# A linear recurrence, norm and gated FFN on eight cores: first loads, joint, tail and GpSimd's sums in another order

### Which function is being tuned?

```python
x = u                                                  # (4, 4096, 1024)
lam = sigmoid(einsum('btd,nd->btn', u, Wl) + bl)       # N = 256
Bu = einsum('btd,nd->btn', u, Wb)
h_t = lam_t * h_(t-1) + Bu_t                           # along T
x = layernorm(x + einsum('btn,dn->btd', H, Wc) + u * Dp)
gate, up = x @ (w_gate / 127).T, x @ (w_up / 127).T    # hidden 3072
h = silu(gate) * up
return layernorm(x + h @ (w_down / 127).T)
```

### What does the change do?

TensorE gets 14 matmuls on a tile of zeros ahead of the first, and ScalarE one sigmoid; the last chunk of the first segment goes bank by bank. In n = 0 ScalarE's copies out of PSUM stand ahead of the variances and three of the norms; the last segment's transposes move from s = 10 to 13 to s = 12, 13 and the next quad's 0, 1. In n = 2 `hid_hi(n - 1, 5)` stands behind two copies, and `xl_t` goes in four parts. GpSimd's first sums of n = 1 wait for the last norm of the first layer, its down sums of n = 1 for VectorE's sums of h (`dve_s`), its sums of n = 3 for x's last low parts. In the last quad two pairs are computed ahead of s = 13. `add_pair` and `finish2` are the same as before but for their place and for `PB`.

```diff
 DF = (0, 0, 0, 0, 1, 1, 2, 1, 2, 2, 2, 1, 2, 2)
 
-DL = (0, 0, 0, 0, 0, 0, 0, 0, 0, 3, 3, 3, 3, 4)
+DL = (0, 0, 0, 0, 0, 0, 0, 0, 0, 4, 4, 4, 4, 0)
+
+PB = (3, 0, 2, 1, 3, 0, 2, 1)
 
...
 
-            for dc in range(DC):
+            e.wait_ge(g_warm, 1)
+            for _ in range(14):
+                e.matmul(bank(7), junk[:, 0:P], junk[:, 0:512], start=True, stop=True)
+
+            for dc in range(DC - 1):
                 for m, (wt, uu) in enumerate([(wlb_hi, u_hi), (wlb_lo, u_hi), (wlb_hi, u_lo)]):
                     if m == 0:
                         e.wait_ge(act_wh, dc + 1)
@@ -313,9 +319,19 @@
                         row = (0, 2, 1, 3)[c]
                         ins = e.matmul(bank(c), wt[:, dc * 512 + row * P:dc * 512 + (row + 1) * P],
                                        uu[0][:, dc * 512:(dc + 1) * 512],
-                                       start=(dc == 0 and m == 0), stop=(dc == DC - 1 and m == 2))
-                        if dc == DC - 1 and m == 2:
-                            ins.then_inc(pe_p, 1)
+                                       start=(dc == 0 and m == 0), stop=False)
+
+            dc = DC - 1
+            e.wait_ge(act_wh, DC)
+            e.wait_ge(act_uh, DC)
+            e.wait_ge(dve_wl, DC)
+            e.wait_ge(dve_ul, DC)
+            for c in range(4):
+                row = (0, 2, 1, 3)[c]
+                for m, (wt, uu) in enumerate([(wlb_hi, u_hi), (wlb_lo, u_hi), (wlb_hi, u_lo)]):
+                    ins = e.matmul(bank(c), wt[:, dc * 512 + row * P:dc * 512 + (row + 1) * P],
+                                   uu[0][:, dc * 512:(dc + 1) * 512], start=False, stop=(m == 2))
+                ins.then_inc(pe_p, 1)
             for g in range(1, NT):
                 for c in range(4):
                     proj(g, c)
                 ins.then_inc(pe_dn, 1)
+
+            def down_end(i0, i1):
+
+
+                n = 2 * NQ - 1
+                v = tiles_of(n - 1)
+                for i in range(i0, i1):
+                    tb, dh = divmod(i, 2)
+                    if tb == 0:
+                        e.wait_ge(dve_e, v - 3 + dh)
+                    elif tb == 1:
+                        if dh == 0:
+                            e.wait_ge(act_g, 4 * n + 3)
+                        else:
+                            e.wait_ge(dve_m, 4 * n + 3)
+                    elif tb == 2:
+                        e.wait_ge(dve_e, v - 1 + dh)
+                    elif tb == 3:
+                        e.wait_ge(dve_c, 6 * n + 5 + dh)
+                    else:
+                        e.wait_ge(dve_e, v + 2 * (tb - 3))
+                    down_last(n, i, 2 * PB[tb] + dh)
 
             di = 0
             for n in range(2 * NQ):
...
-                        tr(3, s - 10, 2 + s % 2)
+                    if n == 0 and s in (12, 13):
+                        tr(3, s - 12, 2 + s % 2)
+                    if n == 1 and s in (0, 1):
+                        tr(3, s + 2, 2 + s % 2)
                     if n >= 2:
                         for _ in range((DF if n == 2 else DN[n % 2])[s]):
                             down(di // 28, di % 28)
@@ -460,21 +500,10 @@
                                 e.wait_ge(dve_e, di + dl - (1 if dl < 2 else 3))
                             down_last(n - 1, dl, (6, 7, 4, 5)[dl % 4])
                             dl += 1
-
-            n = 2 * NQ - 1
-            for i in range(16):
-                if i == 2:
-                    e.wait_ge(act_g, 4 * n + 3)
-                    e.wait_ge(dve_m, 4 * n + 3)
-                if i == 4:
-                    e.wait_ge(dve_c, 6 * n + 6)
-                if i < 2:
-                    e.wait_ge(dve_e, di + 13 + i)
-                elif i in (6, 7):
-                    e.wait_ge(dve_e, di + 9 + i)
-                elif i >= 8:
-                    e.wait_ge(dve_e, di + 16 + i // 2 * 2 - 6)
-                down_last(n, i, (6 + i) % 8)
+                        if s == 12:
+
+                            down_end(0, 4)
+            down_end(4, 16)
 
         @block.scalar
         def _(e):
...
 
+
+            e.wait_ge(g_warm, 1)
+            e.activation(out=sd[:, 0:1], in_=junk[:, 0:1], func=AF.Sigmoid, bias=0.0, scale=1.0)
             for dc in range(DC):
...
                     xh_b(2, 0)
-                if n:
+                if n and n != 2:
                     hid_hi(n - 1, 5)
                 chain_copy(n, 0, 0, sg[0])
+                if n == 1:
+                    b_copy(3, 2, 2)
                 chain_copy(n, 1, 1, su[0])
+                if n == 2:
+                    hid_hi(n - 1, 5)
                 if n and n - 1 < NS:
                     hid_hi(n - 1, 6)
+                if n == 1:
+                    b_copy(3, 3, 3)
                 if n == 0:
                     b_copy(2, 2, 2)
                     b_copy(2, 3, 3)
@@ -700,16 +738,13 @@
                     e.wait_ge(dve_nm2, 2 * (n - NQ))
                     norm2(4 * (n - NQ - 1))
                     norm2(4 * (n - NQ - 1) + 1)
+                chain_copy(n, 2, 0, sg[1])
                 if n == 0:
                     var(3, 2)
-                chain_copy(n, 2, 0, sg[1])
+                chain_copy(n, 3, 1, su[1])
                 if n == 0:
                     var(3, 3)
-                chain_copy(n, 3, 1, su[1])
-                if n == 0:
                     sqrt1(3)
-                    norm1(3, 0)
-                    norm1(3, 1)
                 if n in (NQ + 1, NQ + 2):
                     norm2(4 * (n - NQ - 1) + 2)
                     norm2(4 * (n - NQ - 1) + 3)
@@ -719,30 +754,26 @@
                 if n:
                     hid_hi(n, 0)
                 else:
-                    norm1(3, 2)
-                    norm1(3, 3)
+                    norm1(3, 0)
                 chain_copy(n, 5, 1, su[2])
                 if n == 0:
+                    for b in range(1, 4):
+                        norm1(3, b)
                     silu(n, 0)
                 silu(n, 1)
-                if n == 0:
-                    b_copy(3, 0, 2)
                 silu(n, 2)
                 if n == 0:
                     hid_hi(n, 0)
-                    b_copy(3, 1, 3)
                 hid_hi(n, 1)
                 if n == 0:
-                    b_copy(3, 2, 2)
+                    b_copy(3, 0, 2)
                 hid_hi(n, 2)
                 if n == 0:
-                    b_copy(3, 3, 3)
+                    b_copy(3, 1, 3)
                 if n < NS:
                     hid_hi(n, 3)
                     hid_hi(n, 4)
                 silu(n, 3)
-            hid_hi(2 * NQ - 1, 5)
-
             def var2(tb):
                 i = 2 * (tb % 4) + tb // 4
                 e.wait_ge(dve_e, tiles_of(2 * NQ - 2) + 2 * tb + 2)
@@ -766,6 +797,8 @@
                 var2(tb)
                 if tb:
                     half2(tb - 1)
+                else:
+                    hid_hi(2 * NQ - 1, 5)
             half2(7)
             e.wait_ge(act_o, 16)
...
                                     op=OP.subtract).then_inc(dve_xl, 1)
+
+            def xl_t_part(t, piece, k):
+
+                e.wait_ge(act_xh, 4 * (2 * t + piece + 1))
+                c = slice(k * 512, (k + 1) * 512)
+                ins = e.tensor_tensor(out=xt_ops(t, piece, True)[:, c], in0=tt[:, c],
+                                      in1=xt_ops(t, piece, False)[:, c], op=OP.subtract)
+                if k == 3:
+                    ins.then_inc(dve_xl, 1)
 
             def xl_t(t, piece):
                 e.wait_ge(act_xh, 4 * (2 * t + piece + 1))
...
                             s2(n)
+                        if n == 2 * NQ - 1:
+                            hid_lo(n, 2)
                         chain_add(n, 4)
-                        if n < NS or n == 2 * NQ - 1:
+                        if n < NS:
                             hid_lo(n, 2)
                     if s == 13:
                         chain_add(n, 5)
@@ -1113,8 +1182,10 @@
                             sums(3, n - 1)
                         if s == 3:
                             xl_b(3, n - 1)
-                        if s == 4:
-                            xl_t(3, n - 1)
+                        if s == 4 and n == 1:
+                            xl_t(3, 0)
+                        if s in (4, 5, 6, 7) and n == 2:
+                            xl_t_part(3, 1, s - 4)
                     if n >= 2:
                         for _ in range((DF if n == 2 else DN[n % 2])[s]):
                             add_down(di // 28, di % 28)
@@ -1123,6 +1194,10 @@
                         for _ in range(DL[s]):
                             add_last(n - 1, dl, (6, 7, 4, 5)[dl % 4])
                             dl += 1
+                        if s == 12:
+                            add_pair(0)
+                            add_pair(1)
+                            finish2(0)
 
                     if n == NQ:
                         if s in (8, 10):
...
                 add_pair(tb)
-                if tb == 0:
```

(55 more changed lines are left out.)

### What did one profiled run look like?

One profiled execution on the slowest core, in us unless ns is written; L12 is line 12 of the kernel. 1 busy time (PEld: TensorE's weight loads), 2 busy tenths in 40 slices (PEclk: granted clock), 3 DMA queues, 4 the chain that ended last, 5 costly groups with the idle time before them and its releaser, 6 DMA issues.

```text
span 1132.7 us, 16980 instructions; the slowest of 8 cores (1130.6 to 1132.7 us)
## 1 busy us (share of the span) xinstructions
PE 1099.4 (97%) x5136; PEld 503.7 (44%) x5136; DVE 746.5 (66%) x1071; ACT 409.2 (36%) x628; POOL 370.3 (33%) x359
## 2 busy tenths in 40 slices
PE   7999999989899999999999999999999999999994
PEld 3444455544344444444444444444444444444442
DVE  4535568968876666855667568875676666755466
ACT  4422677766323223222232223441323223222116
POOL 0000001343734453255424443345334552353000
PEclk9999999999999999999999999999999999999997
DMA  8933157568561233213431864663431233214004
GB/s 272 282 134 112 71 153 186 118 222 210 140 112 17 40 56 58 40 17 56 56 56 24 215 135 72 150 170 56 57 56 14 43 56 57 37 20 75 1 1 149
DMA packets 36136, 107.53 MB, mean 95 GB/s; under 512 B 3536, under 2 KB 10704, under 8 KB 35920
## 3 DMA queue, kind: packets, MB, share of 16 engines
q0 software_dynamic: 10368, 37.75, 22.7%
q1 hardware_dynamic: 25536, 68.43, 19.2%
q10 hardware_dynamic: 144, 0.26, 0.1%
HBM read 120.06 MB, written 24.12 MB: 127 GB/s over the span
## 4 chain that ended last, share of the span: by engine, by line
PE 92%; ACT 3%; issue 2%; DVE 2%; DMA 0%; ACTq 0%; DVEq 0%
PE pp L438 49%; PE pp L354 23%; PE pp L249 13%; PE pp L282 3%; PE pp L314 2%; PE pp L376 1%; PE pp L298 1%; ACT junk L751 1%; ACT acc L762 0%; DMA wlb_f<-wlb 0%; ACT rowu L523 0%; DVE sg L950 0%; DVE acc L992 0%; ACT b L531 0%; ACT h_hi L662 0%
## 5 line engine op out<-in xcount | busy, mean ns | idle before, releaser
L992 DVE SCALAR_TENSOR_TENSOR acc<-pp,acc 128x512 f32<-128x512 f32 x324 | 219.0, 686 | 147.1 <-PE pp L354 140.0
L438 PE MATMUL pp<-x_hi,wg_o 128*128 128x512 f16 x672 | 254.7, 379 | 5.1 <-ACT sg L624 4.3
L438 PE MATMUL pp<-x_hi,wu_o 128*128 128x512 f16 x672 | 254.7, 379 | 0.0
L438 PE MATMUL pp<-x_lo,wu_o 128*128 128x512 bf16 x672 | 254.7, 379 | 0.0
L438 PE MATMUL pp<-x_lo,wg_o 128*128 128x512 bf16 x672 | 254.7, 379 | 0.0
L354 PE MATMUL pp<-wd_o,h_hi 128*128 128x512 f16 x616 | 233.4, 379 | 4.2 <-DVE acc L992 4.1
L354 PE MATMUL pp<-wd_o,h_lo 128*128 128x512 f16 x616 | 233.4, 379 | 0.0
L1189 POOL DMA_DIRECT2D wg_o<-wg x24 | 13.9, 579 | 407.9 <-PE pp L438 228.1
L624 ACT COPY sg<-pp 128x512 f32<-128x512 f32 x72 | 41.9, 583 | 219.4 <-PE pp L438 219.4
L1206 POOL TENSOR_TENSOR wg_o<-wg_o 128x512 f16<-128x512 f16 x24 | 28.0, 1166 | 241.2 <-DMA wu_o<-wu 185.3
L438 PEld LDWEIGHTS pp<-x_hi,wg_o 128*128 128x128 f16 x672 | 65.7, 98 | 84.9 <-issue 6.5
(11 more groups left out here) (130 smaller groups left out, 1398.4 us busy)
## 6 DMA issues: line engine op xcount, KB each, us to landing
ut<-u_t SPq DMA_DIRECT2D x28, 512.0 KB, 6.8
wg_o<-wg POOLq DMA_DIRECT2D x24, 512.0 KB, 6.3
wu_o<-wu POOLq DMA_DIRECT2D x24, 512.0 KB, 9.7
wd_o<-wd POOLq DMA_DIRECT2D x24, 512.0 KB, 12.2
acc<-x_s SPq DMA_DIRECT2D x16, 512.0 KB, 6.8
rows<-u_r SPq DMA_DIRECT2D x8, 512.0 KB, 8.9
x_s<-rows SPq DMA_DIRECT2D x8, 512.0 KB, 3.3
out<-acc SPq DMA_DIRECT2D x8, 512.0 KB, 5.8
```

The source lines that it names most:

```text
L438: ins = e.matmul(two(bank(bk)), wt[:, w], xmov(lo, xi, dc), start=(i == 0 and k in (0, 1, 3)), stop=(i == 7 and k in (3, 5, 6)), skip_grou ...
L992: e.scalar_tensor_tensor(out=a, in0=bank(bk), scalar=OF, in1=a, op0=OP.mult, op1=OP.add).then_inc(dve_e, 1)
```

### What were the times without the change?

| what | value |
|---|---|
| time, median of 3 (lowest, highest) | 1135.17 us (1134.95, 1135.29) |
| profiled execution: its time, its span | 1134.23 us, 1132.7 us (cores: 1130.6 to 1132.7) |
| TensorE busy (5136 matmuls) | 1099.4 us, 97% |
| VectorE busy | 746.5 us, 66% |
| ScalarE busy | 409.2 us, 36% |
| GpSimd busy | 370.3 us, 33% |
| granted TensorE clock, mean of a core | 0.992 to 0.996 |
| share of the chain that ended last | PE 92%, ACT 3%, issue 2%, DVE 2% |

### What happened to the run time?

The kernel now needs 2.5% more time.

The kernel after took 1162.76 us (median of 6, 1162.21 to 1163.44) against 1135.23 us (1133.62 to 1135.92): a ratio of 1.0249, 95% interval 1.0232 to 1.0265. It is 27.5 us slower, where 7.3 us faster was forecast.

A forecast was written before the change was run, and what follows sets the result against it. TensorE, busy for 97% of the span, was taken to bound the kernel; 2.7 + 5.0 - 0.4 = 7.3 us, from 1135.2 to 1127.9 us, 8 times in 10 between 1124.8 and 1131.3.

The forecast's parts named there:

- The start: First matmuls: dummies take the slow-clocked ones (2.1 us), table load comes earlier, gap before L249 goes; gain 2.7 us.
- The joint: The joint and first quads: shorter TensorE waits for ScalarE's copies and VectorE's sums, less a new stall; net gain 5.0 us.
- 6.3 us of waits: TensorE's waits of 2.7 and 1.6 us for ScalarE's copies and 2.0 of 4.1 us for VectorE's sums, to be removed.
- new stall: TensorE's first down product now waits for GpSimd's four moved down sums; about 1 us lost.
- The tail: Last quad: first pair 1.7 us sooner, but its finish keeps ScalarE's second variance in place or later; loss 0.4 us.
- The strongest way to slower: GpSimd's down sums hold first down product and VectorE's queue 6 us, tail loses 2 more: 1140 us; slower by over 0.2%: 0.02.

### Why was the prediction wrong?

The main cause of the measured 27.5 us is that the change makes TensorE idle for 4.9 us on all eight cores, ahead of the first down product. From 8 to 11 us after TensorE has come back, at least one pair of cores per execution goes to a granted clock of 0.81 for about 160 us, and that costs those cores 27 us. With the four down sums that cause the wait put back to their old place, the kernel took 1132.57 us and no core showed 0.81 in ten executions. With the wait left as long as it is but filled with 23 matmuls it took 1134.46 us, with half of it filled 1135.43 us, again without 0.81 in ten each. With the wait left and the dummy matmuls at the start taken out it took 1164.08 us. With the down sums put back and 4.9 us of idling put 215 us further on it took 1168.73 us, with pairs of slow cores in all six executions. In sum: 4.9 us of idling, on three kernels, 22 of 23 executions with pairs of cores some 27 us longer and one with pairs longer still; 2.3 us or none at this place, 0 of 30. (The 0.81 itself is read from four of the 22, which were traced; the slow cores of the others are as long and have the same mean clocks, 0.967 to 0.970.) A stop of 4.9 us was enough in these kernels, but it is not the only way there: on one of the chips the kernel before, whose longest stop in mid-kernel is 2.7 us, had pairs of cores about 26 us longer in ten of 26 executions.

Point by point:

- "The start gains 2.7 us": right in sum. The matmuls of the second segment begin at 27.9 in place of 30.5 us (medians of the eight cores), 2.6 us sooner. The dummies take the slow stretch (14 of them from 2.16 us on), and ScalarE's table load starts at 2.1 in place of 4.4 us (core 2). Without the dummies the segment began at 29.2 us in the one execution traced, so they gave 1.2 us of the 2.6, where the forecast had 2.1.
- "The joint gains 6.3 us of waits, less about 1 us of new stall, net 5.0 us": this is the step that failed, three times (and 6.3 less 1 is 5.3). First, the new stall was mis-sized. GpSimd's down sums wait for VectorE's last sum of h, which ends at 290 us, and take 5.8 us beside VectorE's work on SBUF, so that TensorE stands for 4.9 us, not 1; and it restarts at half speed, which costs 1.3 to 2.8 us more (6 to 13 matmuls 0.43 in place of 0.216 us apart, different from core to core). Second, the granted clock was taken as given in the sum. It was read as 0.992 to 0.996 in every core before and not asked what it would do after a longer stop. Third, the 6.3 us of waits didn't go; others took their place.
- Even with no such stall the joint gained nothing. With the down sums put back, the kernel comes to n = 0 1.8 us ahead of before (214.9 against 216.7 us, medians of the eight cores) and to n = 4 1.8 us ahead (361.0 against 362.7 us). It is 7.3 us ahead at n = 1, of which 1.8 us are two transposes that only moved into n = 1, and loses that again. In core 1 TensorE waits 1.0 us for a product of VectorE at the head of n = 1, 0.7 us for a transposed block, 0.6 and 0.9 us for ScalarE's copies, and in n = 2 and 3 another 1.9, 1.6 and 1.6 us for VectorE: 8.3 us. Over all cores TensorE's waits between 205 and 370 us come to 6.7 to 8.3 us, where before has 6.6 to 8.5. VectorE's timeline with the down sums put back (core 1) shows the first of these: GpSimd's sums for n = 1, held back to the last norm (they now start at 243.04 us), run to 258.9 us and so beside VectorE's products and low parts of n = 0, which take 1.6 us each where 0.69 is usual.

```profile
253.09 3.20 DVE L1028 TENSOR_TENSOR h_lo<-sg,h_hi 128x512 bf16<-128x512 f32 x2
256.22 0.68 DVE L992 SCALAR_TENSOR_TENSOR sg<-pp,sg 128x512 f32<-128x512 f32 x1
...
257.78 1.64 DVE L1000 TENSOR_TENSOR sg<-sg,sg 128x512 f32<-128x512 f32 x1
```

  The forecast subtracted the waits that the change removes and didn't ask what the next ones would be once TensorE came 7 us earlier. That the moved collision is the cause of them all is argued from the traces and wasn't tried.
- "The tail loses 0.4 us": right as far as it goes. From the start of n = 4 to ScalarE's second variance, of which the forecast speaks, it is 747.7 to 748.3 us in four cores of before and 748.6 and 748.8 us in the two undisturbed ones of after (in core 2 from 364.1 to 1112.89 us). VectorE's finish of the first pair does stand ahead of the last low part, and TensorE waits 1.4 us for it. But from n = 4 to the end of the span the cores of before take 768.8 to 770.0 us and those two of after 769.2 and 769.4 us, so no loss is left at the end.
- "The strongest way to slower is a long hold of the first down product, 1140 us": the way was the right one, but the forecast priced the idling alone and gave any slowing a chance of 0.02. The cores that keep the full clock end at 1133.5 and 1134.8 us, the others at 1158.9 to 1160.7 (spans of the traced execution); the price lies in the clock.

The Trainium skill, TensorE: Matmul & The Clock Gate, Part 1, says that TensorE is at 1.2 GHz by default and that activity releases it, and that it is throttled again after idling. The traces agree: 0.50 after 4.9 and 3.9 us of idling. The same page of the Trainium skill tells of a peak-current limit of 13/16 of the clock for a whole die once three of its cores run dense matmuls, held while the load lasts. The 0.81 seen here is that ratio, but the measurement differs in the rest: all eight cores ran dense matmuls at 1.00 for most of the span, it took pairs of cores and not whole dies, it came after a stop, and it went away under the same load after about 160 us.

Open: why 3.9 us of idling did not bring it (the kernel before with only GpSimd's three waits and new order of sums, 1136.65 us; of ten executions one took 1233 us and none the 27 us of 0.81 for 160 us) and 4.9 us always did, with 4.6 us in between (two of five) on a chip where the kernel before had slow cores as well; which pair it takes; and what slows the kernel before on that chip, as no such execution of it was traced. In every trace all eight cores stopped within about 3 us of each other, so whether one core's stop alone brings it isn't shown. The half-filled wait shows that the fall to 0.50 alone isn't enough.

### What carries over to other kernels?

Where all cores run dense matmuls, a stop of TensorE of several microseconds in mid-kernel can be far dearer than its length. Here the kernel with the 4.9 us stop took 30 us more than with the down sums put back (1162.8 against 1132.6), and 36 us more with such a stop put into that one (1168.7): 4.9 us of idling, 1.3 to 2.8 at half speed, some 27 at 0.81. A stop of 3.9 us, though, left the kernel before only 0.14% longer (1136.65 us). Before an engine's work is put behind another's to avoid a collision, add up the earliest end of what it now waits for and its own length and compare that with the time when TensorE needs it; where the wait can't be avoided, harmless matmuls in it keep the clock (1134.5 in place of 1162.8 us). Look at the spans and clocks of all cores first: one page of the slowest core shows a long stretch of slow matmuls but not that its neighbours, with the same waits, had none.

### What did the runs show of the hardware that was not expected?

- A granted clock of 0.81 for 159 to 162 us, starting 8 to 11 us after TensorE had returned from a stop of 4.9 us and had reached 1.00 again (from 304 to 308 us up to 465 to 468 us in the joint; from 519 to 521 us up to 680 to 682 us when the stop was put at about 505 us). It holds pairs of cores, the two of a pair within 0.4 us of each other, other pairs each time, and lengthens 160 us of matmuls by 27 us.
- How long a core stayed at 0.50 did not decide whether 0.81 followed. In the traced execution of the kernel after, the two cores that kept the full clock had the most slow matmuls after the stop (11 and 13), the six others 6 or 7; in another execution of the same kernel two cores that kept it had 7 and 8 and two that didn't 10 and 13.
- The lower level of 0.50 after a stop did not come on all cores alike: with 2.3 us of idling four cores of one execution had it for some microseconds (0.61 to 0.76 in a window of 4 us) and four not at all; with 3.9 us all eight had it.
- GpSimd's sums and VectorE's operations on SBUF stretch each other (1.15 to 1.6 us and 0.69 to 1.64 us), while VectorE's operations that read PSUM kept 0.68 us beside them (L992 with pp as its input, above). Putting GpSimd's work later moved the stretch to other operations and didn't shorten it: between 225 and 335 us VectorE is busy for 89.1 us before, 89.9 us after (core 2 of both) and 92.6 us with the down sums put back (core 1).
